# A fused transformer stack on one core: the order of four steps inside the slots of the local-attention stage

## The chip, the cores and the metric

The kernel runs on one core of a Trainium2 chip. The metric is the device time of one execution in microseconds (us). The span in a profile runs from the first to the last instruction of that execution and is slightly shorter. The engines have short names: PE is TensorE, DVE is VectorE, ACT is ScalarE, POOL is GpSimd, SP is SyncE, which issues the transfers. Each engine takes its instructions in the order in which its program lists them, and the engines wait for one another by counting semaphores.

## The reference, cut to what matters

The model has four layers of gated cross attention and feed-forward work on x of shape (4, 256, 128). The change lies in the feed-forward part of layer 0, which is itself a stack of six blocks of local attention (16 heads of 64, windows of 32 tokens that look one window back) and a gelu network:

```python
qkv = x @ Wqkv
q, k, v = heads(split(qkv, 3))
q = l2norm(q) * qs
k = l2norm(k) * ksc
q = q * cos * scale + rotate_half(q) * sin * scale
k = k * cos * inv + rotate_half(k) * sin * inv
out = local_attention(q, k, v)            # 64 keys for each block of 32 queries
x = out.reshape(b, n, INNER) @ Wo + x
...
xn = (x - mu) / jnp.sqrt(var + 1e-05) * g + bln
a, gate = jnp.split(xn @ W1 + b1, 2, -1)
x = a * gelu(gate) @ W2 + b2 + x          # this block 6 times
```

The arithmetic is fp32 throughout.

## The kernel before, in words

Three stages follow one another: a first cross attention, the local stage (pe_local, act_local, dve_local, pool_local), and a long drain with everything else. The local stage is cut into 96 units: six blocks, four batches, two tiles of 128 tokens, two halves of the heads. The loop over `slot` runs 96 times. In each slot every engine does one step of several units at once, so that a unit u is carried through seven slots: its projections in slot u, its transposes (turns) in slot u+2, its scores in u+3, its exponentials in u+4, its weighted sum in u+5, its output projection in u+6. The order of the steps within a slot is written out by hand in the four loop bodies, and it is this order that the change alters.

In a slot PE does: query (L722), the turn of q (L751), the output projection (L823), value (L742), key (L731), the turn of the weights (L792), the turn of k (L759), the scores (L781), the weighted sum (L808). DVE does: the addition of the output to the residual (L2908, L2909), the rotary products of q (L2867 to L2869), the totals of the exponentials (L2897, L2899), the products of k, the mask and the row maxima (L2889, L2891), and last the sums of squares of q and k (L2876, L2877), which signal `summed`. ACT squares q (L1876) and k (L1883), copies results out of the matmul banks (L1890 value, L1897 turned q, L1906 turned k, L1928 turned weights, L1936 weighted sum), takes the exponentials (L1921), and makes the inverse norm of q and k in three tiny dependent activations (`act_norm`, L1912, L1914, L1916) once `summed` has come. POOL does the 128x512 additions and products in SBUF: weights normalised (L4010), k added (L3984), q scaled by its norm (L3991), q added (L3979), k scaled (L3998), scores lowered by their maximum (L4004).

Every fourth unit ends a tile pair, and its layer norm and gelu network are laid over the later slots. It is useful to name a slot by its number modulo 4. A slot of kind 2 has the centring and the variance on PE (L256, L266) and the last matmuls W2 (L698). Kind 3 begins on ACT with the inverse deviation (L271, L273) and on DVE with the renewal of the residual (L2940, L2941) and the normed activations (L278). Kind 0 has the gates on PE (L663, L664, L672). Kind 1 has the hidden matmuls (L680, L681, L689), the gelu on ACT (L1966, L1967), which needs another activation table, and the load of the old table again (L1971), and on DVE the product of L2924. After each slot 15 modulo 16, POOL makes the rotary tables of the next block (L644).

Two waits matter below. `pe_turn_query` of slot s waits until the turned k of the slot before has been copied (`k_kept`), since both use one bank. `pe_weighted` waits until the turned weights have been copied (`p_kept`), and `pe_out` for `o_kept`, which L1936 gives at the end of the slot before. DVE's products of q wait for ACT's square of q.

Of the kernel before, what the change touches and what calls it, by code (L numbers as in the profile page):

```python
# [74 lines left out]
def split(ap, n):  # L75
    return ap.rearrange("p (n k) -> p n k", n=n)
# [137 lines left out]
TURN, SCORE, SOFT, VALUE, OUT = 2, 3, 4, 5, 6  # L214
CENTRE, SQUARE, VAR, RSTD, NORM, SCALE = 10, 10, 10, 11, 11, 11
GATES, KEEP, GATE2, KEEP2, GELU, OPEN, MIX = 12, 12, 12, 13, 13, 13, 13
LAST, HIDE, MERGE, RENEW = 13, 14, 14, 15
ROTS, ES = 3, 3
RAMP = 5
LOCAL_SLOTS = UNITS  # L220
# [10 lines left out]
def ended(slot, lag):  # L231
    lb, rest = divmod(slot - lag, LAYER_UNITS)
    return lb if rest == 0 and 0 <= lb < DEPTH * B else None
# [434 lines left out]
def pe_last_gate(e, s, m, lb):  # L668
    stage, b = home_of(lb)
    rows = FFC[2][1]  # L670
    e.wait_ge(s["gate01_kept"], lb + 1)
    e.matmul(m.bank[FB][0:rows, 0:N], m.W(stage, "W1")[:, FF + 2 * P:2 * FF], m.xn[b], start=True, stop=True,  # L672
             skip_group_check=True).then_inc(s["gate2_made"], 1)
# [34 lines left out]
def live(u):  # L708
    return 0 <= u < UNITS
# [45 lines left out]
def pe_turn_key(e, s, m, u):  # L755
    e.wait_ge(s["k_rotated"], u + 1)
    e.wait_ge(s["q_kept"], u + 1)
    for r in range(UP):
        made = e.transpose(m.bank[TB][:, r * P:(r + 1) * P], m.rot_k[u % ROTS][:, r * P:(r + 1) * P], m.ident)  # L759
    made.then_inc(s["k_turned"], 1)  # L760


def pe_scores(e, s, m, u):
    lb, stage, b, t, half = unit_of(u)
    qT, kT = split(m.qT[u % 2], UP), split(m.kT[(lb % 2) * 2 + half], UP)
    if u >= OUT - SCORE:
        e.wait_ge(s["y_added"], u - (OUT - SCORE) + 1)
    e.wait_ge(s["k_kept"], u + 1)
    if u:
        e.wait_ge(s["masked"], u)  # L770
    opened, renewed = done_by(u + SCORE, HIDE), done_by(u + SCORE, RENEW)
    if opened:
        e.wait_ge(s["a2_done"], opened)
    if renewed:
        e.wait_ge(s["z_ready"], B + renewed)
    for r in range(UP):
        for i in range(4):
            for z in range(2):
                rows = slice(z * DH, (z + 1) * DH)
                at = t * P + i * WINDOW  # L780
                made = e.matmul(m.bank[S0 + z][i * WINDOW:(i + 1) * WINDOW, r * SPAN:(r + 1) * SPAN],  # L781
                                qT[rows, r, i * WINDOW:(i + 1) * WINDOW], kT[rows, r, at:at + SPAN], start=True,
                                stop=True, skip_group_check=True)
    made.then_inc(s["scored"], 1)
# [51 lines left out]
def pe_local(e, s, m):  # L836
    for slot in range(LOCAL_SLOTS):
        if live(slot):
            pe_query(e, s, m, slot)
        if live(slot - TURN):  # L840
            pe_turn_query(e, s, m, slot - TURN)
        if live(slot - OUT):
            pe_out(e, s, m, slot - OUT)
        if ended(slot, GATES) is not None:
            pe_gates(e, s, m, ended(slot, GATES))
        if live(slot):
            pe_value(e, s, m, slot)
            pe_key(e, s, m, slot)
        if slot == 0:
            e.wait_ge(s["x_done"], B)  # L850
            pe_ln_centre(e, s, m, m.bank[FB], m.x[B - 1])
        if slot == 1:
            pe_ln_var(e, s, m, 2 * B - 1, ln_views(m.ln_local), m.bank[FB])
        if ended(slot, CENTRE) is not None:
            pe_centre(e, s, m, ended(slot, CENTRE))
        if live(slot - VALUE):
            pe_turn_weights(e, s, m, slot - VALUE)
        if live(slot - TURN):
            pe_turn_key(e, s, m, slot - TURN)
        if live(slot - SCORE):  # L860
            pe_scores(e, s, m, slot - SCORE)
        if live(slot - VALUE):
            pe_weighted(e, s, m, slot - VALUE)
        if ended(slot, VAR) is not None:
            pe_var(e, s, m, ended(slot, VAR))
        if ended(slot, OPEN) is not None:
            pe_hidden(e, s, m, ended(slot, OPEN))
        if ended(slot, LAST) is not None:
            pe_last_hidden(e, s, m, ended(slot, LAST), min(slot - SCORE + 1, UNITS))
        if ended(slot, GATE2) is not None:  # L870
            pe_last_gate(e, s, m, ended(slot, GATE2))
        if ended(slot, MERGE) is not None:
            pe_ffn_out(e, s, m, ended(slot, MERGE), min(slot - SCORE + 1, UNITS))

# [1018 lines left out]
def act_query(e, s, m, u):  # L1893
    e.wait_ge(s["q_turned"], u + 1)
    if u >= 2:
        e.wait_ge(s["scored"], u - 1)
    e.activation(m.qT[u % 2], m.bank[TB], ACT.Copy).then_inc(s["q_kept"], 1)  # L1897
# [11 lines left out]
def act_norm(e, s, m, u):  # L1909
    norm = m.local_small[u % 4][:, 0:16]  # L1910
    e.wait_ge(s["summed"], u + 1)
    e.activation(norm, norm, ACT.Relu, bias=m.minus_floor).then_inc(s["norm_logged"], 1)  # L1912
    e.wait_ge(s["norm_logged"], 2 * u + 1)
    e.activation(norm, norm, ACT.Ln, bias=m.floor).then_inc(s["norm_logged"], 1)  # L1914
    e.wait_ge(s["norm_logged"], 2 * u + 2)
    e.activation(norm, norm, ACT.Exp, scale=-0.5).then_inc(s["norm_done"], 1)  # L1916
# [39 lines left out]
def act_last_gate(e, s, m, lb):  # L1956
    rows = FFC[2][1]
    e.wait_ge(s["gate2_made"], lb + 1)
    e.activation(m.gate[0:rows, 2 * N:3 * N], m.bank[FB][0:rows, 0:N], ACT.Identity,
                 bias=m.W(home_of(lb)[0], "b1")[0:rows, 5:6]).then_inc(s["gate2_kept"], 1)  # L1960


def act_gelu(e, s, m, lb):
# [1 line left out]
    e.wait_ge(s["gate2_kept"], lb + 1)  # L1965
    e.activation(m.gate[:, 0:2 * N], m.gate[:, 0:2 * N], ACT.Gelu)  # L1966
    e.activation(m.gate[0:rows, 2 * N:3 * N], m.gate[0:rows, 2 * N:3 * N], ACT.Gelu).then_inc(s["gelued"], 1)  # L1967


def act_tables(e):  # L1970
    e.preload_act_table_set("natural_log_exp_and_others")  # L1971


def act_local(e, s, m):
    for slot in range(LOCAL_SLOTS):
        if ended(slot, RSTD) is not None:
            act_ln_end(e, s, m, ended(slot, RSTD))
        if live(slot):
            act_square_query(e, s, m, slot)
        if live(slot - TURN):  # L1980
            act_query(e, s, m, slot - TURN)
        if slot > RAMP:
            act_norm(e, s, m, slot - 1)
        if live(slot - SOFT):
            act_exp(e, s, m, slot - SOFT)
        if ended(slot, KEEP2) is not None:
            act_last_gate(e, s, m, ended(slot, KEEP2))
        if live(slot):
            act_value(e, s, m, slot)
            act_square_key(e, s, m, slot)  # L1990
            if 0 < slot <= RAMP:
                act_norm(e, s, m, slot - 1)
        if live(slot - VALUE):
            act_weights(e, s, m, slot - VALUE)
        if ended(slot, KEEP) is not None:
            act_gates(e, s, m, ended(slot, KEEP))
        if ended(slot, SQUARE) is not None:
            act_ln_start(e, s, m, ended(slot, SQUARE))
        if ended(slot, GELU) is not None:
            act_gelu(e, s, m, ended(slot, GELU))  # L2000
        if live(slot - TURN):
            act_key(e, s, m, slot - TURN)
        if live(slot - VALUE):
            act_out(e, s, m, slot - VALUE)
        if ended(slot, GELU) is not None:
            act_tables(e)
        if slot == 0:
            act_ln_square(e, s, 2 * B - 1, ln_views(m.ln_local), m.bank[FB])
        if slot == 1:
            act_ln_rstd(e, s, 2 * B - 1, ln_views(m.ln_local), m.bank[FB], m.eps)  # L2010
    act_norm(e, s, m, LOCAL_SLOTS - 1)


def act_end_query(e, s, m, u):
# [2004 lines left out]
def pool_local(e, s, m):  # L4019
    for slot in range(LOCAL_SLOTS):  # L4020
        if live(slot - VALUE):
            pool_normalise(e, s, m, slot - VALUE)
        if live(slot - 1):
            pool_add_key(e, s, m, slot - 1)
            pool_norm_query(e, s, m, slot - 1)
        if ended(slot, SCALE) is not None:
            pool_scale(e, s, m, ended(slot, SCALE))
        if live(slot):
            pool_add_query(e, s, m, slot)
        if live(slot - 1) and slot <= RAMP:  # L4030
            pool_norm_key(e, s, m, slot - 1)
        if live(slot - 1) and slot > RAMP:
            pool_norm_key(e, s, m, slot - 1)
        if live(slot - SCORE):
            pool_lower(e, s, m, slot - SCORE)
        if live(slot):
            stage = unit_of(slot)[1]
            if slot % (B * LAYER_UNITS) == B * LAYER_UNITS - 1 and stage < DEPTH:
                pool_tables(e, s, m, stage + 1)
# [569 lines left out]
```

## Time and profile before

| what | value |
| --- | --- |
| time, median of 3 runs | 1242.14 us (1241.18 to 1246.02) |
| time of the profiled execution | 1242.14 us, of which its span is 1240.3 us |
| PE busy | 97% of the span |
| DVE busy | 80% |
| ACT busy | 76% |
| POOL busy | 63% |
| granted TensorE clock, mean | 0.992 |

The busy shares are means over three stages that differ. The page also lists what each engine's idle time ended with. Idle time of an engine that isn't the bottleneck costs nothing by itself.

### The profile page before, as it was taken

The page shows a single profiled execution, that of the slowest core. Times are in us where ns is not written, and L with a number is a line of the kernel's source. Part 1 is how long each engine was busy: PE and PEld are TensorE (multiplying, and loading weights), DVE is VectorE, ACT ScalarE, POOL GpSimd, SP SyncE. Part 2 cuts the span into 40 slices and gives each one's busy share as a digit, 9 for nine tenths or more (in the row PEclk, how much of TensorE's full clock was granted, in tenths as well). Part 3 has the DMA queues.
Part 4 walks back from the last instruction along what each step waited for, and adds up shares of the span by engine and source line. Part 5 has one row for each costly group of instructions (what it writes and reads, how often), then busy time and mean ns, then how long its engine had stood idle before and what let it go on. Part 6 is the DMA issues. An engine that isn't in the chain of part 4 may idle for free.

```text
span 1240.3 us, 44796 instructions
## 1 busy us (share of the span) xinstructions
PE 1199.1 (97%) x17900; PEld 876.6 (71%) x17900; DVE 988.2 (80%) x2513; ACT 940.2 (76%) x2310; POOL 786.1 (63%) x805
## 2 busy tenths in 40 slices
PE   7999998999999999999999999999999999999997
PEld 5777755777777777777777777777777867687553
DVE  3666668988888888888988888888887756778677
ACT  6777776787877777777787787777778668788891
POOL 3444439988888888888888888888884104625000
PEclk9999999999999999999999999999999899999999
DMA  5000024322224322342224222522231020312000
GB/s 219 1 1 2 1 78 108 77 66 62 63 65 113 103 66 63 88 131 62 65 72 142 62 65 64 150 64 65 62 94 40 2 89 2 86 33 94 1 1 18
DMA packets 71743, 81.89 MB, mean 66 GB/s; under 512 B 15456, under 2 KB 63584, under 8 KB 71024
## 3 DMA queue, kind: packets, MB, share of 16 engines
q1 hardware_dynamic: 71536, 79.03, 23.1%
q8 instruction: 143, 2.34, 0.8%
q14 instruction: 64, 0.52, 0.1%
HBM read 31.22 MB, written 0.56 MB: 26 GB/s over the span
## 4 chain that ended last, share of the span: by engine, by line
PE 84%; ACT 5%; DVE 4%; POOL 3%; issue 2%; DMA 0%; SPq 0%; ACTq 0%; DVEq 0%; POOLq 0%
PE banks L808 8%; PE banks L722 6%; PE banks L823 6%; PE banks L742 6%; PE banks L731 6%; PE banks L781 6%; PE banks L792 3%; PE banks L759 3%; PE banks L751 3%; PE banks L391 3%; PE banks L698 2%; ACT arena L2192 2%; PE banks L1143 2%; PE banks L1137 2%; PE banks L420 2%
## 5 line engine op out<-in xcount | busy, mean ns | idle before, releaser
L4004 POOL TENSOR_TENSOR arena<-arena,small 128x512 f32<-128x512 f32 x93 | 97.0, 1043 | 82.7 <-DVE small L2891 82.6
L2867 DVE TENSOR_TENSOR arena<-banks,rotary 128x512 f32<-128x512 f32 x192 | 131.6, 685 | 14.3 <-ACT arena L1883 8.4
L3979 POOL TENSOR_TENSOR arena<-arena 128x512 f32<-128x512 f32 x96 | 122.6, 1277 | 15.0 <-DVE arena L2869 14.8
L607 POOL TENSOR_TENSOR arena<-arena,small 128x512 f32<-128x512 f32 x64 | 66.5, 1040 | 89.8 <-DVE small L534 89.8
L3984 POOL TENSOR_TENSOR arena<-arena 128x512 f32<-128x512 f32 x95 | 120.9, 1272 | 0.2 <-DVE arena L2869 0.2
L3991 POOL TENSOR_TENSOR arena<-arena,small 128x512 f32<-128x512 f32 x95 | 99.2, 1044 | 29.6 <-ACT small L1916 29.6
L808 PE MATMUL banks<-arena 64*64 64x32 f32 x5824 | 105.3, 220 | 4.2 <-issue 4.2
L1936 ACT ACTIVATE arena<-banks 128x512 f32<-128x512 f32 x91 | 54.0, 593 | 69.0 <-PE banks L808 69.0
L722 PE MATMUL banks<-slot,z 128*128 128x512 f32 x192 | 101.1, 608 | 3.0 <-issue 2.0
L808 PEld LDWEIGHTS banks<-arena 64*64 64x64 f32 x5824 | 94.5, 134 | 13.3 <-issue 4.9
L1876 ACT ACTIVATE arena<-banks 128x512 f32<-128x512 f32 x96 | 57.3, 597 | 59.0 <-PE banks L722 58.8
L3998 POOL TENSOR_TENSOR arena<-arena,small 128x512 f32<-128x512 f32 x95 | 99.1, 1043 | 0.0
L731 PE MATMUL banks<-slot,z 128*128 128x512 f32 x192 | 98.9, 597 | 0.0
L742 PE MATMUL banks<-slot,z 128*128 128x512 f32 x192 | 98.6, 595 | 0.0
L823 PE MATMUL banks<-arena,slot 128*128 128x128 f32 x720 | 95.1, 275 | 0.0
L4010 POOL TENSOR_TENSOR arena<-arena,small 128x512 f32<-128x512 f32 x91 | 94.8, 1042 | 0.0
L461 ACT ACTIVATE arena<-arena,small 128x256 f32<-128x256 f32 x128 | 63.7, 500 | 39.9 <-DVE small L566 39.9
L823 PEld LDWEIGHTS banks<-arena,slot 128*128 128x128 f32 x720 | 87.5, 192 | 0.0
L751 PEld LDWEIGHTS banks<-constants,arena 128*128 128x128 f32 x376 | 46.7, 141 | 54.5 <-issue 47.5
L781 PE MATMUL banks<-arena 64*32 64x64 f32 x5952 | 81.6, 224 | 0.0
L2869 DVE TENSOR_TENSOR arena<-banks,rotary 128x256 f32<-128x256 f32 x192 | 79.4, 413 | 0.0
L2868 DVE TENSOR_TENSOR arena<-banks,rotary 128x256 f32<-128x256 f32 x192 | 79.3, 413 | 0.0
(403 smaller groups left out, 3335.4 us busy)
## 6 DMA issues: line engine op xcount, KB each, us to landing
arena<-arena SPq DMA_DIRECT2D x576, 64.0 KB
slot<-in_pack_dram SPq DMA_DIRECT2D x28, 339.5 KB, 3.6
arena<-arena SPq DMA_DIRECT2D x288, 32.0 KB
slot<-in_pack_dram SPq DMA_DIRECT2D x2, 2713.5 KB, 9.3
slot<-in_pack_dram SPq DMA_DIRECT2D x1, 2693.5 KB
slot<-in_pack_dram SPq DMA_DIRECT2D x1, 2316.5 KB
arena<-gate_store SPq DMA_DIRECT2D x8, 256.0 KB, 3.9
slot<-in_pack_dram SPq DMA_DIRECT2D x4, 337.0 KB, 4.0
```

Of the source, the lines that this page charges most:

```text
L722: e.matmul(m.bank[QB], m.zs[b][:, t * P:(t + 1) * P], m.W(stage, "Wqkv")[:, half * BANK:(half + 1) * BANK], start=True, stop=True, skip_gr ...
L731: e.matmul(m.bank[KB], m.zs[b][:, t * P:(t + 1) * P], m.W(stage, "Wqkv")[:, at:at + BANK], start=True, stop=True, skip_group_check=True).t ...
L742: e.matmul(m.bank[VB], m.zs[b][:, t * P:(t + 1) * P], m.W(stage, "Wqkv")[:, at:at + BANK], start=True, stop=True, skip_group_check=True).t ...
L781: made = e.matmul(m.bank[S0 + z][i * WINDOW:(i + 1) * WINDOW, r * SPAN:(r + 1) * SPAN], qT[rows, r, i * WINDOW:(i + 1) * WINDOW], kT[rows, ...
L808: made = e.matmul(m.bank[PB if x else VB][y * DH:(y + 1) * DH, to:to + WINDOW], v[rows, i, k, :], pT[rows, at:at + WINDOW], start=True, st ...
L823: made = e.matmul(m.bank[S0][:, N:N + P], wo[:, c * D:(c + 1) * D], oT[:, k * P:(k + 1) * P], start=(k == 0), stop=(k == UP - 1), skip_gro ...
L2867: e.tensor_tensor(rot, made, cos, ALU.mult)
L3979: e.tensor_tensor(m.rot_q[u % ROTS], m.rot_q[u % ROTS], m.sin_q[u % 2], ALU.add).then_inc(s["q_added"], 1)
L3984: e.tensor_tensor(m.rot_k[u % ROTS], m.rot_k[u % ROTS], m.sin_k[u % 2], ALU.add).then_inc(s["k_added"], 1)
L3991: e.tensor_tensor(q, q, stretch(m.local_small[u % 4][:, 0:UH], DH), ALU.mult).then_inc(s["q_rotated"], 1)
L3998: e.tensor_tensor(k, k, stretch(m.local_small[u % 4][:, UH:2 * UH], DH), ALU.mult).then_inc(s["k_rotated"], 1)
L4004: e.tensor_tensor(p, p, stretch(m.local_small[u % 4][:, 16:24], SPAN), ALU.subtract).then_inc(s["lowered"], 1)
```

## The change

The change moves steps within the slots and adds or removes no arithmetic.

- PE: the turn of k goes from before the scores to behind the weighted sum and all matmuls of the gelu network but W2. In `pe_scores` two waits swap places.
- ACT: the inverse norm of slots after the ramp is no longer made in the next slot behind the copy of q, but at the very end of its own slot. The exponentials and the last gate go ahead of the copy of q. The load of the old activation table comes right behind the gelu, and no longer behind the copies of k and of the weighted sum.
- POOL: the lowering of the scores goes ahead of the scaling of k.

```diff
 def pe_scores(e, s, m, u):
+    e.wait_ge(s["k_kept"], u + 1)
     if u >= OUT - SCORE:
         e.wait_ge(s["y_added"], u - (OUT - SCORE) + 1)
-    e.wait_ge(s["k_kept"], u + 1)
...
-        if live(slot - TURN):
-            pe_turn_key(e, s, m, slot - TURN)
         if live(slot - SCORE):
             pe_scores(e, s, m, slot - SCORE)
...
         if ended(slot, GATE2) is not None:
             pe_last_gate(e, s, m, ended(slot, GATE2))
+        if live(slot - TURN):
+            pe_turn_key(e, s, m, slot - TURN)
         if ended(slot, MERGE) is not None:
             pe_ffn_out(e, s, m, ended(slot, MERGE), min(slot - SCORE + 1, UNITS))
...
     e.activation(m.gate[0:rows, 2 * N:3 * N], m.gate[0:rows, 2 * N:3 * N], ACT.Gelu).then_inc(s["gelued"], 1)
-
-
-def act_tables(e):
     e.preload_act_table_set("natural_log_exp_and_others")
...
-        if live(slot - TURN):
-            act_query(e, s, m, slot - TURN)
-        if slot > RAMP:
-            act_norm(e, s, m, slot - 1)
         if live(slot - SOFT):
             act_exp(e, s, m, slot - SOFT)
         if ended(slot, KEEP2) is not None:
             act_last_gate(e, s, m, ended(slot, KEEP2))
+        if live(slot - TURN):
+            act_query(e, s, m, slot - TURN)
...
-        if ended(slot, GELU) is not None:
-            act_tables(e)
+        if live(slot) and slot >= RAMP:
+            act_norm(e, s, m, slot)
...
-    act_norm(e, s, m, LOCAL_SLOTS - 1)
...
+        if live(slot - SCORE):
+            pool_lower(e, s, m, slot - SCORE)
         if live(slot - 1) and slot > RAMP:
             pool_norm_key(e, s, m, slot - 1)
-        if live(slot - SCORE):
-            pool_lower(e, s, m, slot - SCORE)
```

## Rows read from the trace of the kernel before

**Rows 1.** Busy time by window: PE, PEld, DVE, ACT, POOL, clock, DMA share, GB/s.

```profile
210.50:938.40 727.90, 720.92 (x14402) 539.04 (x14394) 639.19 (x1391) 569.03 (x1204) 612.80 (x604) 1.00 0.32 81
```

**Rows 2.** Chain that ended last, 553 to 588: start, length, what.

```profile
554.70 0.86 PE banks L722 x2
...
559.04 0.44 PE banks L759 x4
...
560.27 1.06 PE banks L808 x64
...
562.86 0.86 PE banks L722 x2
...
564.15 0.89 PE banks L823 x8
...
571.85 0.86 PE banks L722 x2
...
578.58 1.06 PE banks L722 x2
...
586.87 0.86 PE banks L722 x2
```

**Rows 3.** Timeline at the end of the local stage, slot 95.

```profile
939.62 0.31 ACT L1912 ACTIVATE small<-small,eps 128x16 f32<-128x16 f32 x1 [2.75 <-DVE small L2877]
```

**Rows 4.** Timeline of ACT, 554 to 588: start, length, instruction, idle before.

```profile
555.59 0.60 ACT L1876 ACTIVATE arena<-banks 128x512 f32<-128x512 f32 x1 [0.82 <-PE banks L722]
...
559.19 0.59 ACT L1928 ACTIVATE arena<-banks 128x512 f32<-128x512 f32 x1
...
562.42 0.58 ACT L1936 ACTIVATE arena<-banks 128x512 f32<-128x512 f32 x1
563.01 1.28 ACT L1971 ACT_TABLE_LOAD   x1
564.31 0.60 ACT L1876 ACTIVATE arena<-banks 128x512 f32<-128x512 f32 x1
...
570.59 0.47 ACT L271 ACTIVATE arena<-banks,eps 128x256 f32<-128x256 f32 x1
571.10 0.42 ACT L273 ACTIVATE arena<-arena 128x256 f32<-128x256 f32 x1
...
580.68 0.31 ACT L1912 ACTIVATE small<-small,eps 128x16 f32<-128x16 f32 x1
...
581.48 0.61 ACT L1921 ACTIVATE arena<-arena 128x512 f32<-128x512 f32 x1
```

**Rows 5.** Timeline of DVE, 554 to 588.

```profile
563.85 0.68 DVE L2877 TENSOR_REDUCE small<-arena 128x8 f32<-128x512 f32 x1
...
571.36 0.68 DVE L2877 TENSOR_REDUCE small<-arena 128x8 f32<-128x512 f32 x1
...
572.96 0.42 DVE L278 TENSOR_TENSOR xn<-banks,arena 128x256 f32<-128x256 f32 x1
574.08 0.28 DVE L2908 TENSOR_TENSOR z<-z,banks 64x128 f32<-64x128 f32 x1 [0.69 <-PE banks L823]
...
574.70 0.69 DVE L2867 TENSOR_TENSOR arena<-banks,rotary 128x512 f32<-128x512 f32 x1
...
579.97 0.68 DVE L2877 TENSOR_REDUCE small<-arena 128x8 f32<-128x512 f32 x1
...
587.39 0.68 DVE L2877 TENSOR_REDUCE small<-arena 128x8 f32<-128x512 f32 x1
```

**Rows 6.** Timeline of POOL, 554 to 588, slot of kind 3.

```profile
577.47 1.05 POOL L3998 TENSOR_TENSOR arena<-arena,small 128x512 f32<-128x512 f32 x1
```

**Rows 7.** Timeline of all engines, 400 to 420, change of block.

```profile
417.17 2.07 POOL L644 TENSOR_TENSOR rotary<-constants,slot 128x64 f32<-128x64 f32 x8
...
419.27 0.69 DVE L2867 TENSOR_TENSOR arena<-banks,rotary 128x512 f32<-128x512 f32 x1 [0.29 <-POOL rotary L644]
```

**Rows 8.** Timeline of PE, slot 5 of the ramp.

```profile
203.35 0.66 PE L751 MATMUL banks<-constants,arena 128*128 128x128 f32 x4 [1.93 <-POOL arena L3991]
```

## The prediction, made before the changed kernel ran

> **What bounds the kernel now.** I read the busy times by window first: in the local stage, from slot 6 to the end of the loop (728 us), PE is busy for 721 us at full granted clock, while DVE has 639 us, POOL 613 and ACT 569 [rows 1]. Three engines are therefore 78 to 88% full, and PE sets the time. Then I read the chain that ended last over one period of four slots: it is PE from end to end, with no other engine in it. The slots of kind 1, 2, 3 and 0 start at 554.70, 562.86, 571.85 and 578.58 and the next at 586.87: lengths 8.16, 8.99, 6.73 and 8.29 us, a period of 32.17 us [rows 2]. Nothing that shortens another engine's work can shorten this; what makes PE wait lengthens it. So the question is only whether the new order makes PE wait. For that the timelines of ACT, DVE and POOL are read against the slot's start.
>
> **The inverse norm at the end of its own slot.** It waits for DVE's last reduction of the slot. In the trace of before that reduction is late against PE: it ends at 564.53, 572.04, 580.65 and 588.07 in slots of kind 1, 2, 3 and 0 [rows 5], which is 1.67, 0.19, 2.07 and 1.20 us after PE began the next slot [rows 2]. Today ACT has other work then. In the new order it stands still until the reduction has come, and the square of q, which waits behind, can't start before. The kernel before does this once, at its very last slot, and there ACT sat idle 2.75 us for exactly this releaser [rows 3]. The norm itself then holds ACT for 0.80 us (580.68 to 581.48) [rows 4].
>
> Who waits for that? Behind the square of q stand, in ACT's queue, everything up to the copy of the turned weights, which PE needs for its weighted sum. From the square's start to the end of that copy were 4.19 us in kind 1 (555.59 to 559.78), 0.80 of them the norm [rows 4]: 3.39 without it, and some 0.05 for the semaphore (my estimate), so 3.44. In kind 1 the square would start at 1.20 + 0.80 = 2.00 and the weights be ready at 5.44. PE wants them at 560.27 - 554.70 = 5.57, less the 0.44 us of the turn of k, which no longer lies ahead: 5.13 [rows 2]. PE waits 0.31. In kinds 2 and 0 PE has extra matmuls ahead of the weighted sum and the times are level within 0.1 us; in kind 3 the reduction comes at 0.19 and there is cover.
>
> **The inverse deviation** stands first in slots of kind 3 and now also comes after the norm. The reduction at 0.19, the norm's 0.80 and its own 0.93 (570.59 to 571.52) put its end at 1.92 [rows 4, 5]; then DVE needs 0.42 for L278 and 0.62 for the residual (574.08 to 574.70), so that the products of q start at 2.96, or 3.05 with semaphores, where before it was 574.70 - 571.85 = 2.85 [rows 2, 5]. DVE is 0.20 later, and since DVE goes without a gap from there to its reduction (574.70 to 580.65, 5.95 us [rows 5]), this runs on through kind 0 into the norm and the weights of kind 1: PE's wait there becomes 0.51.
>
> **The table load right behind the gelu.** Before, L1936 ends at 563.00 and the load follows it; the next activation starts 1.30 us after the load's start [rows 4]. With the load in front, `o_kept` would come at 564.30, 1.44 after the next slot's start, and PE's output projection begins 564.15 - 562.86 = 1.29 into it [rows 2]. To this come some 0.15 for the overlap with the gelu that is lost and for the semaphore (my estimate): PE waits about 0.3. The Trainium skill (ScalarE: Activation LUTs, section on what ACT_TABLE_LOAD costs) says that a switch costs a drain of about 1.38 us besides the load's 1.28. The trace has the same load, 1.28, but the next activation begins 1.30 after its start, with no second piece; by the page the wait would be 1.7 and not 0.3, so I go by the row.
>
> **The turn of k at the slot's end** adds nothing to PE. It puts the copy of k (0.6 us) between the end of the slot and the turn of q, and the copy of the weighted sum behind it. Both are wanted at 0.86 and 1.29 us of the next slot; by the durations in rows 4 they come at 0.8 and 1.25. I take zero, with 0.25 us a slot as the upper end. The swapped waits in the scores both lie behind; they cost nothing. Moving the exponentials ahead of the copy of q costs nothing where they are ready; the copy of q isn't wanted until the slot's end.
>
> **POOL.** The scaling of k (1.04 us [rows 6]) filled a time in which POOL now waits for the maxima, and comes behind it. POOL still has room in ordinary slots. At a change of block it has not: the tables take 2.07 us, and DVE already waits 0.29 for them [rows 7]. They now come 1.04 later, and so do the normalised weights for PE's turn. Five changes of block at about 1.2 us, between the 0.8 that DVE can't absorb and the 1.4 if PE's turn is held in full: 6 us.
>
> **Start of the stage.** From slot 7 to about 12 there is no gelu network, and a slot is as short as kind 3's 6.73. The new ring (reduction, norm 0.80, square 0.60, DVE 5.95, semaphores 0.1) takes 7.45 [rows 4, 5]. Five slots at 0.7 make 3 us. In the ramp the exponential now holds up the copy of q and through it the turn of k: 1 us.
>
> **The sum.** 0.51 + 0.30 and 0.05 for the levels in kinds 0 and 2 is 0.86 a period, 20.5 periods: 17.6. With 6, 3 and 1 that is 27.6; I take 2 off, as PE has a few gaps in the local stage (less than 1% of rows 1) that take some of the waits in. The profiled execution took 1242.14 us, which is also the median (span 1240.3), so the forecast is 1242.1 + 25.6 = 1268 us, 2.1% slower.
>
> **The rivals.**
> - The cover holds: PE's matmuls run from what is already copied, and the waits of ACT land where it idled anyway. For it: ACT is busy only 569 of 728 us [rows 1]. Against it: the wait is for a late event in a queue that PE needs within 3.44 us. Only ramp and tables pay a little: 1244. Decided by whether the weights come before 5.13 in kind 1. 9%.
> - Faster: the norm is made earlier for POOL, which in the ramp held PE up at the turn of q for 1.93 us [rows 8]. If four such waits go, and nothing new comes, it is 1242 - 7 = 1235. It needs the norm of slots 0 to 4 to move, and those stay where they are; from slot 6 PE has no such wait to give. It decides if PE's wait for POOL's L3991 is what is left in the local stage. 5%.
> - The bank turns bind too: the copies of k and of the weighted sum come 0.25 us late in every slot. 82 slots at 0.25 add 20: 1288. The margin in the paragraph above is 0.05, so it takes little. 21%.
> - The table switch has a second piece as long as its load: 21 gelu networks fall into the loop, and at 1.28 each this is 27 more: 1295. Rows 4 speak against it. The page named above has such a rule. 5%.
> - The forecast, 60%.
>
> **Numbers.** No change to be told from noise is within 0.5%, 1236 to 1248. Faster 0.05, same 0.10 (the first rival and a little of the forecast), slower 0.85. The range goes from 1251 (half of the periodic term, small ends for the tables and the start) to 1292, which leaves the first two rivals and the last outside. The forecast's own range is 1256 to 1280.
>
> **What would show it.** Of the changed kernel: ACT's L1912 idle for DVE's L2877 in most slots, for about 1 us or more; PE with waits ahead of L808 in slots of kind 1, released by ACT's L1928, and ahead of L823 in slots of kind 2, released by L1936; the period at 33.0 and not 32.2 us; kind 3 unchanged; POOL's wait for L1916 gone. If PE's waits sit at L751, released by L1906, it is the third rival. If PE shows no waits while the period is still longer, I have the matmuls' own cost wrong. The prediction fails if DVE's reduction comes earlier against the slot once ACT and POOL are reordered, or if the waits of several engines add up instead of lying in one another's shadow.

## The result and the profile after

The changed kernel takes 1282.78 us (median of 4 runs, 1277.29 to 1286.73) against 1241.74 for the kernel before in the same comparison: a ratio of 1.0315, 95% interval 1.0279 to 1.0351. It is 41 us slower; forecast were 26.

Both programs have the same instructions, and the loop still has 96 slots. From the query matmul (L722) of slot 0 to that of slot 95 it is 751.6 us before and 790.2 after, so 38.6 us of the loss lie in the loop. Busy time in the loop, same columns as [rows 1]:

```profile
210.50:975.00 764.50, 738.82 (x14396) 534.88 (x14397) 636.50 (x1388) 565.83 (x1204) 612.14 (x604) 0.99 0.30 78
```

DVE, ACT and POOL are busy for as long as before, within 5 us each. Only PE's row has changed: 25.7 us not busy in this window, where [rows 1] has 7.0. (The modelled ends of the matmuls hide short waits, so the rest of the loss looks like busy time.) What ended PE's own waits in the middle of the loop is in the list of waits, 215 to 925 (us in total, times, longest); first the kernel before, then the changed one. "issue" stands where the profile shows nothing that PE waited for. Line numbers of DVE and POOL are six lower in the changed kernel: its L2871 is L2877 of the kernel before, and its L4004 is L4010, the normalised weights.

```profile
PE banks L808 <- issue: 4.2, 7, 1.2
PE banks L722 <- issue: 2.0, 2, 1.1
```

```profile
PE banks L808 <- issue: 7.4, 11, 1.7
PE banks L808 <- ACT arena L1928: 5.7, 18, 0.6
PE banks L751 <- ACT arena L1906: 5.2, 16, 0.3
PE banks L792 <- POOL arena L4004: 3.9, 4, 1.1
```

Before, PE waited for no engine in this window. After, it waits at three places for named releasers: for the weights (L1928) mostly in slots of kind 1, for the copy of k (L1906) in slots of kind 2 alone, and for POOL in the slots 16, 48, 64 and 80, behind changes of block. The gaps that only say issue have grown too. The chain that ended last shows the same in one period; compare [rows 2], where it is PE alone (start, length, what):

```profile
508.61 0.32 ACT small L1912
...
511.72 0.60 ACT arena L1883
512.32 0.48 ACT arena L1928
...
512.82 1.28 ACT L1966
...
514.11 0.63 ACT arena L1966
...
515.07 0.91 ACT L1968
...
516.36 0.61 ACT arena L1906
...
517.10 0.63 PE banks L751 x4
```

It runs from the norm through all of ACT's work in the slot of kind 1, through both table loads (1.28 us each), to the copy of k (L1906), for which PE waits with the turn of q. In ACT's timeline the norm waits for DVE's reduction, as at one place in [rows 3]; here it is the norm of slot 43, of kind 3:

```profile
535.10 0.31 ACT L1912 ACTIVATE small<-small,eps 128x16 f32<-128x16 f32 x1 [0.90 <-DVE small L2871]
```

Its whole group, from the waits between 215 and 925:

```profile
ACT small L1912 <- DVE small L2871: 26.9, 43, 1.1
```

And PE's two waits of that period, in its timeline:

```profile
512.85 1.13 PE L808 MATMUL banks<-arena 64*64 64x32 f32 x64 [0.17 <-ACT arena L1928]
...
517.10 0.63 PE L751 MATMUL banks<-constants,arena 128*128 128x128 f32 x4 [0.33 <-ACT arena L1906]
```

The slot lengths, taken as medians of the distances between the starts of L722 from slot 16 on, without the changes of block:

| kind of slot | before | after | difference |
| --- | --- | --- | --- |
| 1 | 8.13 | 8.53 | 0.40 |
| 2 | 8.99 | 9.57 | 0.58 |
| 3 | 6.81 | 6.81 | 0 |
| 0 | 8.19 | 8.28 | 0.09 |
| period | 32.12 | 33.19 | 1.07 |

Over 20 periods this is 21.4 us. At the five changes of block the slots of kinds 0 and 1 are 7.2 us longer in all than before; the table's 0.49 a period is in that, so the changes of block themselves cost 4.7. The first 16 slots take 115.9 us and not 108.0, 7.9 more, of which 4.5 lie in slots 3 to 6, the ramp. There, from 196 to 222, the list of waits has new entries:

```profile
PE banks L792 <- POOL arena L4004: 1.9, 1, 1.9
PE banks L759 <- ACT arena L1897: 1.3, 1, 1.3
```

The kernel before has 0.6 us for the first and nothing for the second. That leaves 4.6 of the loop's 38.6 us for gaps that no engine is named for and for the lower clock behind some of them. The last 2 us are in the drain.

### The profile page after: what moved, and what is told of

It reads as the page before. It is cut to its first block, busy times and chain, and to the rows that moved or that the text cites. A ratio compares the mean times of both kernels' runs of the same rounds, so it can differ in the third digit from the quotient of the medians.

```text
span 1280.5 us, 44796 instructions
## 1 busy us (share of the span) xinstructions
PE 1215.7 (95%) x17900; PEld 871.3 (68%) x17900; DVE 986.7 (77%) x2513; ACT 938.3 (73%) x2310; POOL 785.7 (61%) x805
## 3 DMA queue, kind: packets, MB, share of 16 engines
q8 instruction: 143, 2.34, 0.8%
## 4 chain that ended last, share of the span: by engine, by line
PE 46%; DVE 19%; ACT 18%; issue 11%; POOL 5%; DMA 1%; SPq 0%; DVEq 0%; ACTq 0%; POOLq 0%
PE banks L823 3%; PE banks L808 3%; PE banks L391 2%; DVE arena L2862 2%; DVE arena L2861 2%; DVE small L2870 2%; PE banks L1143 2%; PE banks L1137 2%; PE banks L420 2%; DVE arena L2883 2%; DVE arena L2863 2%; DVE small L2871 2%; PE banks L1165 2%; PE banks L405 2%; PE banks L751 2%
## 5 line engine op out<-in xcount | busy, mean ns | idle before, releaser
L1906 ACT ACTIVATE arena<-banks 128x512 f32<-128x512 f32 x94 | 56.1, 597 | 139.5 <-PE banks L759 139.3
L3973 POOL TENSOR_TENSOR arena<-arena 128x512 f32<-128x512 f32 x96 | 122.7, 1278 | 26.3 <-DVE arena L2863 26.2
L808 PE MATMUL banks<-arena 64*64 64x32 f32 x5824 | 107.3, 221 | 15.5 <-issue 8.3
L3978 POOL TENSOR_TENSOR arena<-arena 128x512 f32<-128x512 f32 x95 | 121.4, 1278 | 0.2 <-DVE arena L2863 0.2
L808 PEld LDWEIGHTS banks<-arena 64*64 64x64 f32 x5824 | 95.8, 135 | 27.0 <-ACT arena L1928 11.4
L722 PE MATMUL banks<-slot,z 128*128 128x512 f32 x192 | 100.1, 603 | 1.3 <-DVE arena L2863 0.9
L823 PE MATMUL banks<-arena,slot 128*128 128x128 f32 x720 | 97.9, 279 | 0.0
L4004 POOL TENSOR_TENSOR arena<-arena,small 128x512 f32<-128x512 f32 x91 | 95.0, 1044 | 0.0
L751 PEld LDWEIGHTS banks<-constants,arena 128*128 128x128 f32 x376 | 42.0, 142 | 75.4 <-issue 68.1
L823 PEld LDWEIGHTS banks<-arena,slot 128*128 128x128 f32 x720 | 88.0, 192 | 0.5
L2902 DVE TENSOR_TENSOR z<-z,banks 64x128 f32<-64x128 f32 x90 | 25.0, 278 | 75.4 <-PE banks L823 75.4
```

Of the source, the lines that this page charges most:

```text
L722: e.matmul(m.bank[QB], m.zs[b][:, t * P:(t + 1) * P], m.W(stage, "Wqkv")[:, half * BANK:(half + 1) * BANK], start=True, stop=True, skip_gr ...
L808: made = e.matmul(m.bank[PB if x else VB][y * DH:(y + 1) * DH, to:to + WINDOW], v[rows, i, k, :], pT[rows, at:at + WINDOW], start=True, st ...
L823: made = e.matmul(m.bank[S0][:, N:N + P], wo[:, c * D:(c + 1) * D], oT[:, k * P:(k + 1) * P], start=(k == 0), stop=(k == UP - 1), skip_gro ...
L3973: e.tensor_tensor(m.rot_q[u % ROTS], m.rot_q[u % ROTS], m.sin_q[u % 2], ALU.add).then_inc(s["q_added"], 1)
L3978: e.tensor_tensor(m.rot_k[u % ROTS], m.rot_k[u % ROTS], m.sin_k[u % 2], ALU.add).then_inc(s["k_added"], 1)
```

## The experiments

**Norm at the end, alone.** To the kernel before:

```diff
-        if slot > RAMP:
-            act_norm(e, s, m, slot - 1)
...
+        if live(slot) and slot >= RAMP:
+            act_norm(e, s, m, slot)
```

> The kernel before with one edit: the inverse norm is made at the end of its own slot. Theory A (the edits share one cover): the square of q comes about 1 us later, but the turn of k still stands ahead of the weighted sum and gives PE 0.44 us of cover, so that PE waits only about 0.1 us in slots of kind 1. Time 1245 to 1252, of the 41 us lost less than a third. Theory B (the late norm is the whole cause): the loss is here, 1272 to 1283, with waits of L808 for L1928 in most periods.

Measured: 1267.96 us, ratio 1.0220 (1.0186 to 1.0253). Neither fits: more than theory A said, without the waits that theory B needs. From 215 to 925:

```profile
PE banks L808 <- issue: 13.1, 17, 1.6
PE banks L722 <- issue: 3.3, 3, 2.2
PE banks L808 <- ACT arena L1928: 2.0, 7, 0.5
```

The wait for the weights is small, as theory A had it. The larger part is an idle PE inside the weighted sum, after some of its 64 matmuls have run, where the program has no wait.

**Norm back, the rest of the change kept.**

```diff
+        if slot > RAMP:
+            act_norm(e, s, m, slot - 1)
...
-        if live(slot) and slot >= RAMP:
-            act_norm(e, s, m, slot)
```

> The changed kernel with the inverse norm back in the next slot, behind the copy of q. Theory A: the late table load remains ahead of the copies of k and of the weighted sum, so slots of kind 2 still begin with a wait at L751 for L1906 of a few tenths; with the POOL order at the changes of block this leaves 5 to 18 us: 1247 to 1260. Theory B: 1242 to 1246, nothing is left without the late norm.

Measured: 1279.15 us, ratio 1.0299 (1.0268 to 1.0330). Both theories fail, and the interval overlaps that of the changed kernel (1.0279 to 1.0351). The wait at L751 stays (kind 2: 9.57, as in the changed kernel), kind 1 falls to 8.32, and the gaps named issue at L808 are 11.4 us where the changed kernel has 7.4. The late norm costs 27 us by itself, and within the change too little to be told from nothing.

**Turn of k at the slot's end, alone.**

```diff
-        if live(slot - TURN):
-            pe_turn_key(e, s, m, slot - TURN)
         if live(slot - SCORE):
...
+        if live(slot - TURN):
+            pe_turn_key(e, s, m, slot - TURN)
         if ended(slot, MERGE) is not None:
```

> The kernel before with one edit: the turn of k at the slot's end. Theory A: by itself it costs nothing to 3 us, since the weights come at 5.13 us of a slot of kind 1, where PE then wants them: 1242 to 1245. Rival of the prediction (the copies of k and of the weighted sum come late in every slot): 0.25 us in each of 82 slots, 1262, with waits at L751 for L1906 in slots of every kind.

Measured: 1264.51 us, ratio 1.0190 (1.0157 to 1.0223). Slots of kind 2 are 9.84 us, 0.85 more than before, kind 1 0.19 more, kind 3 the same. The wait isn't at L751:

```profile
PE banks L808 <- ACT arena L1928: 12.9, 21, 0.6
PE banks L722 <- issue: 2.6, 4, 1.2
PE banks L808 <- issue: 1.3, 2, 0.9
```

ACT's timeline at the end of a slot of kind 1 says why. The copy of k now waits for the slot's end, and the table load stands behind it and the copy of the weighted sum:

```profile
575.89 0.60 ACT L1906 ACTIVATE arena<-banks 128x512 f32<-128x512 f32 x1 [0.91 <-PE banks L759]
576.38 0.59 ACT L1936 ACTIVATE arena<-banks 128x512 f32<-128x512 f32 x1
576.99 1.28 ACT L1971 ACT_TABLE_LOAD   x1
578.28 0.60 ACT L1876 ACTIVATE arena<-banks 128x512 f32<-128x512 f32 x1
```

The next slot begins at 575.69, so the square of q starts 2.59 us into it; in [rows 2, 4] it is 564.31 - 562.86 = 1.45. All behind it is late by as much, down to the weights. In the change this does not arise, since the load lies ahead of the copies. The gaps named issue, though, are few here: 3.9 us, 1.3 of them at L808.

**POOL's order, alone.**

```diff
+        if live(slot - SCORE):
+            pool_lower(e, s, m, slot - SCORE)
         if live(slot - 1) and slot > RAMP:
             pool_norm_key(e, s, m, slot - 1)
-        if live(slot - SCORE):
-            pool_lower(e, s, m, slot - SCORE)
```

> The kernel before with one edit: POOL lowers the scores ahead of scaling k. Theory A: only the five changes of block pay, 1.0 to 1.4 us each, with waits at L792 for POOL: 1247 to 1249. Rival: POOL is late in every slot and PE waits for its results all along: over 1260. Second rival: the order of POOL costs nothing by itself, 1242 to 1243.

Measured: 1263.24 us, ratio 1.0176 (1.0126 to 1.0226), some 15 us more than theory A. The four executions lie far apart, 1256.37 to 1270.67; the trace is that of the longest.

```profile
PE banks L808 <- issue: 13.8, 15, 1.7
PE banks L792 <- POOL arena L4010: 3.4, 3, 1.2
PE banks L722 <- issue: 2.4, 2, 1.3
```

PE waits for POOL only at the changes of block. The rest is again issue at L808.

**The kernel before, a second trace.**

> The kernel before, unchanged, for a second trace. The first one has 6.1 us of gaps inside PE's dense matmul groups that no semaphore explains (issue), the kernels with one edit have 4 to 18 us of them. If these gaps are a matter of the single execution, this trace has them in another number, anywhere from 4 to 18 us. If they follow from the order of the engines, it has 5 to 8 us again and in the same slots (9, 17, 32, 42, 64, 78, 82).

Measured: one run, 1243.69 us. The gaps named issue are 6.8 us in all (6.1 in the first trace), in slots 9, 13, 17, 32, 42, 48, 64, 78, 80, 82 and 95. Their places follow from the kernel; their lengths vary a little (slot 64: 1.15 and 0.63 us in the first trace, 2.23 in the second).

**Table load early, alone.**

```diff
             act_gelu(e, s, m, ended(slot, GELU))
+            act_tables(e)
...
-        if ended(slot, GELU) is not None:
-            act_tables(e)
```

> The kernel before with one edit: the old activation table is loaded right behind the gelu. Theory (the prediction's third step): the copy of the turned k comes 1.3 us later in slots of kind 1, so slots of kind 2 begin with a wait of PE at L751 for L1906, 0.5 us in each of 21: 1250 to 1256. Rival: the wait is owed to the turn of k at the slot's end, and with that turn in its old place there is none: 1241 to 1244.

Measured: 1254.79 us, ratio 1.0081 (1.0052 to 1.0111). The theory holds in place and size: kind 2 takes 9.63 us, 0.64 more, all else is unchanged.

```profile
PE banks L751 <- ACT arena L1906: 7.6, 19, 0.4
PE banks L808 <- issue: 4.1, 6, 1.1
PE banks L722 <- issue: 1.3, 2, 1.1
```

**Exponentials ahead of the copy of q, alone.**

```diff
-        if live(slot - TURN):
-            act_query(e, s, m, slot - TURN)
...
             act_last_gate(e, s, m, ended(slot, KEEP2))
+        if live(slot - TURN):
+            act_query(e, s, m, slot - TURN)
```

> The kernel before with one edit: exponentials and last gate ahead of the copy of q. Theory: no cost but 1 to 2 us in the ramp, where the exponential waits for POOL and the copy of q with it: 1242 to 1245. Rival: the copy of q comes too late for the turn of k, which still stands ahead of the scores, in slots where the exponential is late: over 1250 and waits at L759 for L1897.

Measured: 1275.85 us, ratio 1.0233 (1.0174 to 1.0291). Three of the four executions took 1275 to 1278 us, one 1262.34. I had this edit at a microsecond. The page's waits have PE waiting for no engine from 215 to 925, and yet:

```profile
PE banks L808 <- issue: 24.7, 22, 2.4
```

What the edit does is let the copy of q end later, though still in time for the turn of k. In this kernel, in a slot of kind 0, it ends at 392.85 and the turn starts at 394.05, 1.20 us later:

```profile
392.27 0.58 ACT L1897 ACTIVATE arena<-banks 128x512 f32<-128x512 f32 x1
```

```profile
394.05 0.60 PE L759 MATMUL banks<-constants,arena 128*128 128x128 f32 x4
394.58 0.86 PE L781 MATMUL banks<-arena 64*32 64x64 f32 x64
395.37 0.78 PE L808 MATMUL banks<-arena 64*64 64x32 f32 x38
397.47 0.65 PE L808 MATMUL banks<-arena 64*64 64x32 f32 x26 [1.33 <-issue]
```

In the kernel before the same distance is 2.20 (L1897 ends at 378.42, L759 starts at 380.62). The median of it over the loop is 2.20 before, 1.12 with the norm at the end and 0.90 here; with POOL's order it is 2.20, but there the normalised weights precede their turn (L792) by 1.57 where it was 2.39. So the kernels with many gaps are those in which something that PE waits for ahead of the scores comes close, yet in time.

**POOL's order with all of PE's code shifted.** Besides POOL's order, at the start of PE's program:

```diff
+            for _ in range(96):
+                e.wait_ge(s["const_loaded"], 32)
             pe_cross0(e, s, m)
```

> The kernel with POOL's order changed alone, and 96 waits that are already met at the start of PE's program, which move all of PE's code by that many instructions. In the traces of the kernels that share a PE program the gaps called issue come at the same instruction of the same slot. Theory (PE's instructions arrive late at fixed places of the code): the gaps move to other slots and places, their sum stays 4 to 18 us, and the time stays within 1% of the unshifted one's 1263. Rival (they belong to the slot, by a wait that the trace doesn't show): they stay in slots 9, 13, 17, 24, 32, 46.

Measured: 1263.74 us, ratio 1.0153 (1.0125 to 1.0181). In kernels that share a PE program the gaps come at the same instruction: slot 9 with 5 matmuls of L808 left, slot 17 with 17, slot 24 with 13, slot 46 with 22, slot 53 with 11, slot 57 with 24. Here the places are others (slot 9 with 29 left, 16 with 10, 45 with 8, 52 with 3, 56 with 17), their sum 15.0 us and not 17.6, the time the same. The page of this run counts 44844 instructions where the others have 44796: the 96 waits are 48 instructions, and from 5 matmuls left to 29 are 24 matmuls with their 24 weight loads, 48 as well. So the gaps inside L808 belong to places of the code. The gaps at L722 in slots 32 and 64, each the first slot of a block of the model, did not move; what they wait for stays open.

The places can be counted. The trace has 36650 instructions of PE: 17900 weight loads, 17900 matmuls and 850 others, nearly all waits. The transfers for instructions in the page are 143 packets with 2.34 MB, 16 KB each, and 36650 are 143.2 times 256, so a packet holds 256 instructions. Four slots hold 638 loads, 638 matmuls and 31 waits, 1307 in all, which is five times 256 and 27 more. This is why a gap comes back four slots on and 13 or 14 matmuls earlier in the group. Counted through the whole program, all 154 gaps inside L808 from slot 7 on, in all 14 traces and in the shifted program too, have the same remainder when divided by 256 (192 or 193). Below, a block of instructions is the 256 from one such place to the next.

The trace also has the start and the end of each packet, one for each block. Of the 167 gaps at the start of a block, in all 14 traces, each ends 1.18 to 1.62 us after the block's packet has landed (median 1.38), and none of the other 1475 blocks starts sooner than 1.18 us after it. So what PE waits for in these gaps is its next instructions.

The Trainium skill (Runtime: NRT & Kernel Launch, section on instruction fetch mechanics) says that instructions are fetched in blocks of 16 KiB, 256 instructions, and that crossing a boundary is mostly hidden. The traces here agree with the block, by the counts above. Hidden it is only in part: in the kernel with the exponentials first, the gaps are 28 us.

**A needless wait.** The decisive one. To the kernel before, in the turn of k:

```diff
     e.wait_ge(s["q_kept"], u + 1)
+    e.wait_ge(s["v_kept"], u + TURN + 1)
```

> The kernel before with one added wait: the turn of k also waits for the copy of the slot's value (L1890), which in the trace of before ends 0.2 us (kind 1) to 0.7 us (kind 0) ahead of the turn's start, so that it is always met. Theory (PE's instructions come late into the dense groups unless PE's queue was let through well ahead of them): the gaps called issue inside L808 grow from 6 us to 15 to 30 us at the same places of the code, with no new wait for an engine: 1252 to 1275. Rival (a wait that is met in time costs nothing, the gaps have another cause): 1241 to 1246, gaps of 4 to 8 us.

Measured: 1297.20 us, ratio 1.0426 (1.0394 to 1.0458). The copy that it waits for still ends ahead of the turn, by 0.14 us at the least and 0.41 in the median, and yet the wait costs 54 us, more than the whole change and above my range.

```profile
PE banks L809 <- issue: 33.4, 22, 2.6
PE banks L722 <- issue: 2.6, 2, 1.8
```

No engine is named (L809 is L808 of the other kernels). The gaps come at the same places as before, slot 9 with 5 matmuls left first of all, and are longer: 1.64 us there and not 0.66, and 41.1 in all and not 6.1. Slot 9 shows how (us; PE's sequencer passes the instruction with the scores' waits, L770 here L771, before the array comes to the scores):

| kernel | scores' waits passed | scores start | packet starts | packet lands | PE goes on | gap |
| --- | --- | --- | --- | --- | --- | --- |
| before | 234.67 | 236.02 | 235.94 | 237.10 | 238.62 | 0.66 |
| exponentials first | 237.19 | 237.77 | 238.40 | 239.28 | 240.66 | 0.89 |
| needless wait | 235.47 | 236.03 | 236.73 | 238.18 | 239.65 | 1.64 |

The scores start at the same time in the first and the last. But the added wait holds the sequencer 0.80 us longer, its lead over the array shrinks from 1.35 to 0.56 us, and the packet starts 0.79 us later, in all three 1.2 to 1.3 us after the waits are passed. The list of transfers has these packets alone in 0.1 us, from 235.9 in the kernel before and from 236.7 here (packets, MB, share of 16 engines' time):

```profile
q8 instruction: 1, 0.02, 72.6%
```

```profile
q8 instruction: 1, 0.02, 90.7%
```

What follows a long gap can add to it. The stretch behind this one has a granted clock of 0.59, mostly the lower level of 1.2 GHz, after 1.00 in the stretch before, in which PE was idle for 1.6 us (windows, columns as in [rows 1]):

```profile
233.00:236.00 3.00, 3.00 (x17) 1.78 (x15) 2.69 (x7) 2.87 (x8) 3.00 (x4) 1.00 0.35 87
236.00:239.60 3.60, 2.02 (x124) 1.79 (x123) 3.53 (x9) 0.78 (x2) 3.28 (x4) 1.00 0.29 68
239.60:243.00 3.40, 3.35 (x15) 2.22 (x16) 0.46 (x1) 1.60 (x3) 2.62 (x3) 0.59 0.31 76
```

The slot with the gap takes 8.89 us (7.82 before) and the next 9.46 (7.80 before). Six such stretches of lower clock lie in this kernel's loop, each right behind a gap of 1.4 to 2.0 us; the kernel before has one, in the ramp. So 35 of the 54 us are longer gaps; the rest is this clock and 0.11 to 0.14 us more in each slot of kinds 1 and 2, not split further.

**Exponentials first and the turn of k last, together.** The two edits above in one kernel.

> The kernel before with two edits together: the exponentials ahead of the copy of q, and the turn of k at the slot's end, where the copy of q is early again. Alone they cost about 31 and 23 us. Theory: the gaps of the first (28 us) go, since nothing late stands ahead of the scores any more, and the waits at L808 for L1928 in kind 2 stay: 1262 to 1270, gaps under 10 us. Rival (the exponentials' place costs by itself): the losses add, 1285 to 1300, gaps over 20 us.

Measured: 1268.76 us, ratio 1.0199 (1.0169 to 1.0229). Losses of 31 and 23 us make 26 together. The gaps of the first are gone:

```profile
PE banks L808 <- ACT arena L1928: 12.8, 21, 0.6
PE banks L722 <- issue: 3.5, 3, 1.3
PE banks L808 <- issue: 1.6, 3, 0.8
```

With the turn of k behind the weighted sum, the late copy of q no longer stands ahead of the scores.

**Turn of k between scores and weighted sum.**

```diff
-        if live(slot - TURN):
-            pe_turn_key(e, s, m, slot - TURN)
         if live(slot - SCORE):
             pe_scores(e, s, m, slot - SCORE)
+        if live(slot - TURN):
+            pe_turn_key(e, s, m, slot - TURN)
```

> The kernel before with the turn of k between the scores and the weighted sum, so that four transposes part the two dense groups. Theory: the gaps inside L808 (6 to 7 us) shrink to 2 to 4, and nothing else waits, since the weighted sum keeps its place: 1237 to 1242, at best a little faster than before. Rival: the copy of k comes later and with it the load of the table, and slots of kind 2 wait: over 1246.

Measured: 1252.36 us (6 runs), ratio 1.0076 (1.0050 to 1.0102). The gaps shrink as expected, from 6.1 to 3.9 us. But it is slower, without any waits. The chain shows it: every slot is longer, kinds 1, 2, 3 and 0 by 0.15, 0.16, 0.07 and 0.16 us. The turn of k takes 0.59, in [rows 2] 0.44.

```profile
564.32 0.79 PE banks L781 x53
565.11 0.59 PE banks L759 x4
565.70 1.06 PE banks L808 x64
```

The first 128-row matmul behind a group of 64-row tiles comes out 0.15 longer. The same lies in L722 behind L808, 1.06 for 0.86 in [rows 2]. Here it is paid twice a slot.

**POOL's old order in the changed kernel.** The edit of POOL's order, shown above, taken out of the change.

> The changed kernel with POOL's old order. Theory: the waits of L792 for POOL at the changes of block go (4 to 5 us) and the normalised weights are early again, so the gaps inside L808 lose a part; the waits of kinds 1 and 2 stay: 1270 to 1278, 5 to 12 us less than the changed kernel. Rival: POOL's order matters nowhere but in the tables, 1 to 3 us.

Measured: 1272.52 us, ratio 1.0229 (1.0193 to 1.0266), 10 us less than the changed kernel. The waits at L792 for POOL are gone and the gaps fall from 10.1 to 8.0 us:

```profile
PE banks L808 <- ACT arena L1928: 6.0, 19, 0.7
PE banks L751 <- ACT arena L1906: 5.7, 18, 0.3
PE banks L808 <- issue: 5.3, 6, 1.9
```

No version beats the kernel before.

## Why the prediction was right or wrong, point by point

- **PE sets the time, and the change can only make it wait.** Right: no other engine's busy time moved, and PE's waits appeared.
- **The late norm.** The mechanism is there: ACT waits for L2871 43 times from 215 to 925, and PE for the weights in kind 1. But the wait for L2871 is 0.6 us in the mean and comes in half of the slots, where I had about 1 us in most. The size per period was 0.51; all of kind 1 is 0.40 longer, of which 0.21 goes when the norm is put back. That the norm is the weightiest step was wrong: putting it back gives no more than a few us, within noise.
- **The inverse deviation.** Its lateness was to run on through kind 0 into kind 1. Kinds 3 and 0 are unchanged within 0.1, which fits; the 0.20 itself was not measured.
- **The table load.** Forecast 0.3 in kind 2 at L823, released by L1936. Measured 0.58, at L751 released by L1906: the copy of k comes ahead of the other in the queue and is wanted 0.43 earlier, which I had not worked out. The edit alone costs 0.64. This is the mis-sized term of the period, 0.3 short. By my own list of signs, waits at L751 for L1906 mean the third rival. They do not: that rival has them in every slot, and they come in kind 2 alone, also where the load is the only edit.
- **No second piece of the table switch.** Right: in the changed kernel the activation behind L1968 starts 516.36 - 515.07 = 1.29 us after the load's start.
- **The turn of k costs nothing.** Wrong: alone it costs 23 us, as the table load behind the copies is then late by the copy's wait. I had weighed it only against the turn of q. What it costs within the change was not measured; slots of kind 3, where it has no gelu and no load near it, are unchanged.
- **The exponentials cost nothing.** This step was furthest off: 31 us alone. The copy of q was in time for its reader, as I said, but in time isn't enough, see below.
- **POOL.** The changes of block cost 4.7 us for a forecast of 6. That POOL's order costs nothing in ordinary slots was wrong: alone it costs 22 us and undone in the change it gives 10.
- **The start.** Forecast 3 for slots 7 to 12 and 1 for the ramp, measured 3.4 in slots 7 to 15 and 4.5 in slots 3 to 6. It is the ramp that was mis-sized; the turn of k at the slot's end has 4.2 there by itself.
- **The gaps.** I took 2 us off for them. They cost 4.6, clock included: wrong in sign.
- **The sum.** Periods 21.4 for 17.6, changes of block 4.7 for 6, start 7.9 for 4, gaps and clock 4.6 for -2, drain 2 for 0: 40.6 for 25.6. The direction held, and the time lies in the wide range (1251 to 1292) but above the forecast's own (1256 to 1280). The edits alone cost 27, 23, 22, 10 and 31 us, in all 113. The change costs 41 since its parts cover one another. Three of these I had at nothing or nearly nothing in ordinary slots; that the total came near all the same is luck.

Shown is that the gaps without a releaser stand at the starts of blocks of 256 instructions, that PE goes on 1.2 to 1.6 us after the block's packet has landed, and that the gaps grow when a wait ahead of the scores is met later, though still in time. Shown in slot 9 of three kernels, and not followed through all others, is the link between the two: the packet starts when the sequencer has passed the scores' waits, so a sequencer that is held there has its next block late. Not shown is why slots 32 and 64 begin with gaps at L722 that stay when the code is shifted, and whether a gap causes the lower clock behind it.

## What to carry to other kernels

When an engine is saturated with many short instructions, look not only at whether its waits are met but at how early, since its sequencer must run ahead to have the next instructions fetched; a copy that ends 0.9 us ahead of its reader may cost 30 us where 2.2 us cost nothing. Measure edits of order together as well as alone, since single costs needn't add: here 113 us of parts made 41. Where idle time says issue, count the instructions up to it and compare with the instruction packets. And price a moved instruction against everything that stands behind it in its queue, the table load above all, and not against its own reader alone.

## What the runs showed that I had not expected

- A semaphore wait that is met before the array needs it costs 54 us of 1243 at one place in PE's queue, as it takes 0.80 us of the sequencer's lead.
- PE's idle time called issue inside L808 sits only where the count of PE's instructions has one remainder by 256, and ends 1.18 to 1.62 us after a 16 KB instruction packet has landed.
- Behind some of the long gaps (1.64 us in the one shown) the granted clock is about 0.6, and the slot that follows takes 1.7 us more.
- The first 128-row matmul after 64-row tiles takes 0.15 to 0.2 us longer.
